# Attention scores as float32 matmuls on four groups of 32 rows, and an attention phase written out tile by tile

## The chip, the cores and the metric

The kernel runs on one core of one Trainium2 chip. The metric is the device time of one execution in microseconds (us). Three runs of the kernel before took 1276.45 us in the median (1274.9 to 1277.35).

## The reference, cut to what matters

Four batches of 1024 rows with 256 features pass through a cross-attention with 16 heads of 16 features against 77 context rows, and then through a feed-forward part with one shared and seven routed experts, of which each row takes two. The change touches the attention alone.

```python
def _L0_xattn_ref(x, context, context_mask, Wq, Wk, Wv, Wo):
    q = (x @ Wq).reshape(B, N, HEADS, hd).transpose(0, 2, 1, 3)      # x is layer-normed
    k = (context @ Wk).reshape(B, M, HEADS, hd).transpose(0, 2, 1, 3)
    v = (context @ Wv).reshape(B, M, HEADS, hd).transpose(0, 2, 1, 3)
    scores = jnp.einsum('bhid,bhjd->bhij', q, k) * scale
    scores = jnp.where(context_mask[:, None, None, :], scores, max_neg)
    attn = jax.nn.softmax(scores, axis=-1)
    out = jnp.einsum('bhij,bhjd->bhid', attn, v)
    return out.transpose(0, 2, 1, 3).reshape(B, N, DIM) @ Wo

x = x + _L0_xattn_ref(_layernorm(x), ctx_768, mask, Wq, Wk, Wv, Wo)
x = x + _L0_ffn_ref(_layernorm(x), ...)
```

## The kernel before, in words

The 4096 rows are 32 tiles of 128 rows, eight to a batch. The attention phase runs from about 32 to 305 us of the execution; the feed-forward part with the experts follows and is not changed.

The order of work is written out by hand. Every engine has a `step` function which is called once per tile; `tile(o)` in it is the tile that lies `o` places from the current one, and `has(o)` tells whether there is one. A step mixes the work of several tiles: scores of tile t, softmax and output of tile t-1, the second layer norm of t-2, the router's logits of t-3, and layer norm and queries of t+1. Engines meet only through semaphores, and each works through its own queue in order. Four steps are written out at the start, four stand in a loop that turns six times (`phase_a`), and the last are written out again.

For each tile the queries are transposed: `qT` has the 16 features of 8 heads on 128 partitions, in two halves. For the scores, the queries (`qT_hi`, `qT_lo`) and the keys are each held as a high and a low part in the single-pass float32 format, and a half's 8 x 77 scores are two times three matmuls of 308 columns: high x high, low x high, high x low (L532). For that the keys of a batch have been laid out as a block matrix, 128 rows by 8 x 77 columns, zero outside a head's own 16 rows (L233). VectorE does it for batch 0, and GpSimd for the other three in the steps of tiles 1 to 3, beside the value matrix (L228). VectorE makes the low part of the queries (L925).

A half's scores fill two banks, so that the two halves use banks 0 to 3. VectorE takes the maximum over the 77 keys (L914) and subtracts it (L916), ScalarE takes the exponential (L705), and TensorE transposes the probabilities in five blocks a half (L513) into banks 4 and 5, from which ScalarE copies three blocks and VectorE two (L921). TensorE multiplies them with the values (L523); column sums come with it, and VectorE normalises (L953, L955). The output is transposed (L544), copied by ScalarE (L701), projected (L618), and added to the input by VectorE (L937). Layer-norm statistics are VectorE's (L904, L907); GpSimd makes the deviation from them (L407 to L412), and ScalarE applies it (L712). Queries are L538, the router's logits L608.

Of the kernel before, what the change touches and what calls it, by code (L numbers as in the profile page):

```python
# [56 lines left out]
VCOLS = CH * HMAX * VW  # L57
ARENA = (UNROLL + 4) * D + KT * P + 2 * KT * SCP
# [17 lines left out]
def program(nc, x, ctx_w, mask, mask_t, experts, consts, token_no, pads, out):  # L76
# [5 lines left out]
    with ExitStack() as stack:  # L82
# [48 lines left out]
        smax = sb("smax", [P, KT, HH])  # L131
# [40 lines left out]
        qT_hi, qT_lo = (sb(n, [P, KT * P], F32R) for n in ("qT_hi", "qT_lo"))  # L172
        hids = [a[:].rearrange("p f n -> p (f n)") for a in (hid_hi, hid_lo)]
        km_hi, km_lo = (a[:, cut(0, KT * B * M)].rearrange("p (k n) -> p k n", k=KT) for a in hids)
        keys_hi, keys_lo = (w[1][:, cut(0, B * KT * SC)].rearrange("p (b k n) -> p b k n", b=B, k=KT) for w in (w_hi, w_lo))
# [22 lines left out]
        dv_valx, st_val, ld_valc, dv_vals, dv_parts, po_lay = (sem(n) for n in ("dv_valx", "st_val", "ld_valc", "dv_vals", "dv_parts", "po_lay"))  # L198
# [6 lines left out]
        pe_s, pe_pta, pe_ptb, pe_pv = (sems(n, 2) for n in ("pe_s", "pe_pta", "pe_ptb", "pe_pv"))  # L205
        ac_xnt, ac_qt, ac_ont, ac_x2t = (sem(n) for n in ("ac_xnt", "ac_qt", "ac_ont", "ac_x2t"))
        ac_exp, ac_pt = sems("ac_exp", 2), sems("ac_pt", 2)
        dv_max, dv_sub, dv_pt, dv_ql = sems("dv_max", 2), sems("dv_sub", 2), sems("dv_pt", 2), sem("dv_ql")
# [14 lines left out]
        def lay(eng, b, what, halves=range(KT)):  # L223


            for h in halves:
                if what == "values":
                    i = eng.tensor_tensor(vals[:, b, h, :].rearrange("p (c j w) -> p c j w", c=CH, j=HMAX),  # L228
                                          bc(val_c[:, b, h, :].rearrange("p (c w) -> p c w", c=CH), 2, HMAX),
                                          bc(valsel_s, 3, VW), ALU.mult)  # L230
                else:
                    for k_m, keys in ((km_hi, keys_hi), (km_lo, keys_lo)):
                        i = eng.tensor_tensor(keys[:, b, h, :].rearrange("p (h k) -> p h k", h=HH),  # L233
                                              bc(k_m[:, h, cut(b * M, M)].bitcast(F32), 1, HH), bc(head_s, 2, M), ALU.mult)
            return i
# [256 lines left out]
        def _(pe):  # L492
# [54 lines left out]
            def step(s, has, tile, batch):  # L547
# [51 lines left out]
                if has(1):  # L599
                    query(1).then_inc(pe_qp, 1)  # L600
# [590 lines left out]
```

## Time and profile before

| | |
|---|---|
| median of three runs | 1276.45 us |
| span of the profiled execution, first to last instruction | 1270.8 us |
| own time of the profiled execution beyond its span | not given by the page |
| TensorE matmul busy | 1208.5 us (95%) |
| TensorE weight load busy | 1179.7 us (93%) |
| VectorE busy | 637.2 us (50%) |
| ScalarE busy | 455.1 us (36%) |
| GpSimd busy | 372.5 us (29%) |

The busy shares are means over both phases. Matmuls are pipelined, and their ends are modelled, so the starts of successive matmuls or weight loads say how fast TensorE goes, and their durations don't. The names PE, PEld, DVE, ACT and POOL stand for TensorE's matmuls, TensorE's weight loads, VectorE, ScalarE and GpSimd. In a row in time, "x5" are five like instructions merged, and the bracket gives the idle time before them and what ended it.

### The profile page before, as it was taken

To read this page: it belongs to the slowest core of one execution; us is meant where nothing else is said; L and a number is where in the kernel's file an instruction comes from. 1 tells how busy PE (TensorE), PEld (TensorE's weight loads), DVE (VectorE), ACT (ScalarE), POOL (GpSimd) and SP (SyncE) were. 2 spreads that over 40 slices of the span, in tenths; PEclk is the share of its full clock that TensorE was granted. 3 is DMA by queue.
4 is the path that set the end of the run, shared out by engine and by line. 5 is a ranking of instruction groups with operands and counts; after the bars stand their busy time and mean duration, and the time that the engine had idled before them with its cause. 6 is when DMAs were issued, how large, how long until landed. Compare 5 with 4: busy or idle time off the path is not lost.

```text
span 1270.8 us, 26954 instructions
## 1 busy us (share of the span) xinstructions
PE 1208.5 (95%) x9771; PEld 1179.7 (93%) x9772; DVE 637.2 (50%) x1268; ACT 455.1 (36%) x836; POOL 372.5 (29%) x490
## 2 busy tenths in 40 slices
PE   5789999998999999999999999999999999999995
PEld 2689999997999999999999999999999999999995
DVE  4567777775663333334533635454436335533442
ACT  0345555554342322223322424342234223322221
POOL 0273333333027720000232332232223322332232
PEclk9899999998999999999999999999999999999998
DMA  5422112212352211111322243241122411221121
GB/s 93 136 68 62 59 61 66 66 62 71 126 145 31 50 50 50 41 33 50 125 33 33 34 129 119 35 129 30 23 33 33 128 25 29 33 33 21 29 33 17
DMA packets 69965, 77.03 MB, mean 61 GB/s; under 512 B 27932, under 2 KB 66332, under 8 KB 68892
## 3 DMA queue, kind: packets, MB, share of 16 engines
q1 hardware_dynamic: 52532, 37.63, 11.0%
q0 software_dynamic: 16160, 19.22, 9.3%
q10 hardware_dynamic: 1240, 19.75, 4.0%
q8 instruction: 20, 0.33, 0.1%
q14 instruction: 13, 0.11, 0.0%
HBM read 53.61 MB, written 23.19 MB: 60 GB/s over the span
## 4 chain that ended last, share of the span: by engine, by line
PE 82%; DVE 5%; DMA 5%; issue 4%; POOL 2%; SPq 1%; ACT 0%; POOLq 0%; DVEq 0%; ACTq 0%
PE ps L658 45%; PE ps L644 23%; PE ps L523 5%; PE ps L532 4%; PE ps L630 2%; PE ps L513 2%; DVE smax L914 2%; DMA out_rows<-arena,rows_s 2%; PE ps L544 1%; DMA arena<-xn_d 1%; DVE stat L904 1%; DVE arena L921 1%; PE ps L499 1%; DMA mask_k<-in_mask_t 1%; DMA val_d<-raw 1%
## 5 line engine op out<-in xcount | busy, mean ns | idle before, releaser
L658 PE MATMUL ps<-xT_hi,w_hi 128*128 128x256 f32 x1664 | 472.3, 284 | 0.6 <-DVE arena L1001 0.6
L658 PE MATMUL ps<-xT_lo,w_hi 128*128 128x256 f32 x1664 | 472.0, 284 | 0.0
L658 PE MATMUL ps<-xT_hi,w_lo 128*128 128x256 f32 x1664 | 471.9, 284 | 0.0
L658 PEld LDWEIGHTS ps<-xT_hi,w_hi 128*128 128x128 f32 x1664 | 320.7, 193 | 0.8 <-DVE arena L1001 0.8
L658 PEld LDWEIGHTS ps<-xT_lo,w_hi 128*128 128x128 f32 x1664 | 320.7, 193 | 0.0
L658 PEld LDWEIGHTS ps<-xT_hi,w_lo 128*128 128x128 f32 x1664 | 320.7, 193 | 0.0
L768 ACT ACTIVATE arena<-ps 128x512 f32<-128x512 f32 x208 | 124.2, 597 | 544.3 <-PE ps L658 542.3
L1001 DVE TENSOR_TENSOR arena<-arena,ps 128x512 f32<-128x512 f32 x208 | 142.9, 688 | 333.9 <-PE ps L658 331.5
L462 POOL DMA_INDIRECT out_rows<-arena,rows_s x74 | 120.6, 1630 | 429.5 <-DVE rows_s L1024 385.2
L644 PE MATMUL ps<-w_hi,hid_hi 128*128 128x256 f32 x832 | 240.4, 289 | 0.2 <-issue 0.2
L644 PE MATMUL ps<-w_lo,hid_hi 128*128 128x256 f32 x832 | 236.1, 284 | 0.0
L644 PE MATMUL ps<-w_hi,hid_lo 128*128 128x256 f32 x832 | 236.0, 284 | 0.0
L644 PEld LDWEIGHTS ps<-w_hi,hid_hi 128*128 128x128 f32 x832 | 160.3, 193 | 0.4 <-issue 0.4
L644 PEld LDWEIGHTS ps<-w_hi,hid_lo 128*128 128x128 f32 x832 | 160.5, 193 | 0.0
L644 PEld LDWEIGHTS ps<-w_lo,hid_hi 128*128 128x128 f32 x832 | 160.2, 193 | 0.0
L701 ACT ACTIVATE hid_hi<-arena 128x512 fp32r<-128x512 f32 x208 | 130.0, 625 | 59.8 <-DVE arena L1001 59.8
L995 DVE TENSOR_TENSOR hid_lo<-arena,hid_hi 128x512 fp32r<-128x512 f32 x208 | 142.8, 687 | 5.1
L473 POOL DMA_INDIRECT arena<-xn_d,slots_g x72 | 75.5, 1049 | 186.7 <-DMA slots_g<-table_d 151.6
L1023 DVE TENSOR_SCALAR arena<-ps,slots_m 128x256 f32<-128x256 f32 x72 | 31.5, 479 | 110.2 <-PE ps L644 101.7
L452 POOL DMA_INDIRECT table_d<-pay,pos x64 | 62.2, 972 | 77.0 <-DVE routes L1100 57.8
L523 PEld LDWEIGHTS ps<-vals,arena 128*128 128x128 f32 x640 | 75.4, 193 | 0.0
L523 PE MATMUL ps<-vals,arena 128*128 (+2 forms) x640 | 74.5, 273 | 0.0
(133 smaller groups left out, 1315.1 us busy)
## 6 DMA issues: line engine op xcount, KB each, us to landing
raw<-in_experts ACTq DMA_DIRECT2D x6, 3072.0 KB, 10.7
arena<-in_x SPq DMA_DIRECT2D x64, 128.0 KB, 2.1
raw<-in_experts SPq DMA_DIRECT2D x2, 3072.0 KB, 10.9
x_d<-x SPq DMA_DIRECT2D x32, 128.0 KB, 2.0
xn_d<-xn SPq DMA_DIRECT2D x32, 128.0 KB, 1.7
arena<-xn_d SPq DMA_DIRECT2D x16, 256.0 KB, 2.9
arena<-x_d SPq DMA_DIRECT2D x16, 256.0 KB, 2.9
out_rows<-arena SPq DMA_DIRECT2D x16, 256.0 KB
```

What stands on the lines that cost most here:

```text
L452: po.indirect_dma_start(out=table_d, out_offset=bass.IndirectOffsetOnAxis(ap=pos[:, k, t:t + 1], axis=0), in_=pay[:, k, t, :], in_offset=N ...
L462: po.indirect_dma_start(out=out, out_offset=bass.IndirectOffsetOnAxis(ap=rows_s[:, t:t + 1], axis=0), in_=y[:, t, :], in_offset=None, comp ...
L473: po.indirect_dma_start(out=xin[:, t, :], out_offset=None, in_=xn2_d, in_offset=bass.IndirectOffsetOnAxis(ap=slots_g[:, t, 0:1], axis=0)). ...
L523: i = mm(ps[:, M2, cut((half * HH + FIRST_HEAD[c]) * VW, n)], probT[:, half, cut(c * P, P)], of_batch(vals, batch, half, cut(c * HMAX * VW ...
L532: i = mm(ps[:, S0 + 2 * half + q, 0:n], a[:, cut(half * P, P)], of_batch(b, batch, half, cut(q * n, n)), start=k == 0, stop=k == 2)
L644: i = mm(ps[:, Y_BANK + t, 0:D], a[:, f, cut(t * P, P)], w[par][:, cut(o, D)], start=f == 0 and n == 0, stop=f == FT - 1 and n == 2)
L658: i = mm(ps[:, bank, cut(f * BLK, BLK)], w[par][:, cut(o, P)], a[:, k, :], start=k == 0 and n == 0, stop=k == KT - 1 and n == 2)
L701: return nc.scalar.activation(dst, src, ACT.Copy)
L768: nc.scalar.activation(gate[:, p % 2, :], ps[:, GATE + p % 2, :], ACT.Silu).then_inc(b_silu[p], 1)
L995: V.tensor_tensor(hid_lo[:, pair, :], hid[:, pair, :], hid_hi[:, pair, :].bitcast(F32), ALU.subtract).then_inc(b_hlo[p], 1)
L1001: V.tensor_tensor(hid[:, cut(2 * p, 2), :].rearrange("p f n -> p (f n)"), gate[:, p % 2, :], ps[:, UP + p % 2, :], ALU.mult).then_inc(b_h[ ...
L1023: V.tensor_scalar(y[:, t, :], ps[:, Y_BANK + t, 0:D], slots_m[:, t, 1:2].bitcast(F32), None, ALU.mult)
```

## The change: what it does

The scores are computed in plain float32. The queries are kept once, as `qT`. The keys are held as 128 rows by 2 x 77 columns for each half: partitions 32j to 32j + 31 carry the features of two heads, and a column block has zeros for the other head of the two. A score matmul takes 32 partitions of queries and keys and gives two heads, 154 columns. The four groups of 32 partitions write to four different banks, and both halves of a tile to the same four. All eight matmuls of a tile follow each other, and one semaphore tells of all of them; they wait until the subtraction of the tile before has read the banks.

VectorE then takes one maximum over all 16 heads and subtracts half by half. Its reciprocal and normalisation for the tile before now stand behind both subtractions. The low part of the queries is gone on VectorE, as is the layout of keys on GpSimd and VectorE; two multiplications with a parity column build all keys at once. ScalarE takes both exponentials before it copies the queries and the attention output. TensorE does both halves of the queries in one go, and the transposes of tile t+1 before the attention of t-1. The loop of four steps is written out, so all 32 tiles are straight code.

```diff
-        qT_hi, qT_lo = (sb(n, [P, KT * P], F32R) for n in ("qT_hi", "qT_lo"))
...
+        qT = sb("qT", [P, KT * P])
+        keys = sb("keys", [P, B, KT, 2 * M])
...
         def phase_a(eng, step, first, last, with_batch=False):
-            lo, hi = UNROLL, TILES - UNROLL
-            for i in range(first, lo):
-                peeled(step, i, with_batch)
-            with eng.Fori(lo // UNROLL, hi // UNROLL) as u:
...
-            for i in range(hi, last + 1):
+            for i in range(first, last + 1):
                 peeled(step, i, with_batch)
...
                     if tile(0) == 1:
-                        po.wait_ge(dv_parts, 1)
                         po.wait_ge(ld_valc, 16)
-                    lay(po, tile(0), "keys")
-                    lay(po, tile(0), "values").then_inc(po_lay, 1)
+                    lay_values(po, tile(0)).then_inc(po_lay, 1)
...
-            def score(half, batch):
-                n = SC // 2
-                for q in range(2):
-                    for k, (a, b) in enumerate(((qT_hi, keys_hi), (qT_lo, keys_hi), (qT_hi, keys_lo))):
-                        i = mm(ps[:, S0 + 2 * half + q, 0:n], a[:, cut(half * P, P)], of_batch(b, batch, half, cut(q * n, n)),
-                               start=k == 0, stop=k == 2)
-                i.then_inc(pe_s[half], 1)
+            def score(batch):
+                for half in range(KT):
+                    for j in range(RG):
+                        q = cut(j * RGP, RGP)
+                        k = keys[q, batch, half, :] if isinstance(batch, int) else keys[q, bass.ds(batch, 1), half, :]
+                        i = mm(ps[:, S0 + j, cut(half * 2 * M, 2 * M)], qT[q, cut(half * P, P)], k, start=True, stop=True)
+                i.then_inc(pe_s, 1)
...
+                    if has(-1):
+                        pe.wait_ge(dv_sub[1], tile(0))
+                    score(now)
...
-            def shift(half, n):
+            def shift(n):
+                scores = ps[:, cut(S0, RG), 0:KT * 2 * M].rearrange("p j (h k) -> p j h k", k=M)
+                dv.wait_ge(pe_s, n)
+                V.tensor_reduce(smax[:], scores, AX.X, ALU.max).then_inc(dv_max, 1)
+                dv.wait_ge(dv_max, n)
+                for half in range(KT):
+                    V.tensor_tensor(prob[:, half, 0:SC].rearrange("p (j h k) -> p j h k", j=RG, k=M),
+                                    scores[:, :, cut(2 * half, 2), :], bc(smax[:, :, cut(2 * half, 2)], 3, M),
+                                    ALU.subtract).then_inc(dv_sub[half], 1)
```

TensorE's queue before, from the transposes of the second layer norm to the attention: one half's scores.

```order
L544 MATMUL ps<-consts_s,xn 128x128 [waits dv_ql,ac_xn2]
L544 MATMUL ps<-consts_s,xn 128x128
L532 MATMUL ps<-w_hi,qT_hi 128x308 [waits dv_ql,ac_qt]
L532 MATMUL ps<-w_hi,qT_lo 128x308
L532 MATMUL ps<-w_lo,qT_hi 128x308
```

The same place in the changed kernel (lines have moved by about 20).

```order
L526 MATMUL ps<-consts_s,xn 128x128 [waits ac_qt,ac_xn2]
L526 MATMUL ps<-consts_s,xn 128x128
L514 MATMUL ps<-keys,qT 128x154 [waits dv_sub1,ac_qt]
L514 MATMUL ps<-keys,qT 128x154 x7
L526 MATMUL ps<-consts_s,arena 128x128 [waits ac_x2t,ac_xn]
L526 MATMUL ps<-consts_s,arena 128x128
```

Both halves' scores stand here now, behind a wait for the last subtraction (`dv_sub1`), and the transposes of the next tile's rows have moved up behind them.

TensorE's queue before, at the end of a tile, from the second half of the scores on.

```order
L532 MATMUL ps<-w_lo,qT_hi 128x308
L538 MATMUL ps<-arena,consts_s 128x128 [waits ac_xnt]
L538 MATMUL ps<-arena,consts_s 128x128
L513 MATMUL ps<-consts_s,arena 128x128 [waits ac_exp0]
L513 MATMUL ps<-consts_s,arena 128x128 x2
L544 MATMUL ps<-consts_s,att 128x128 [waits dv_norm]
L544 MATMUL ps<-consts_s,att 128x128
L538 MATMUL ps<-arena,consts_s 128x128 x2
L608 MATMUL ps<-consts_s,xn2T 128x7 [waits ac_x2t]
L608 MATMUL ps<-consts_s,xn2T 128x7
L513 MATMUL ps<-consts_s,arena 128x128 [waits ac_ont]
L513 MATMUL ps<-consts_s,arena 128x128
```

The end of a tile in the changed kernel.

```order
L520 MATMUL ps<-arena,consts_s 128x128 [waits ac_xnt]
L520 MATMUL ps<-arena,consts_s 128x128 x3
L493 MATMUL ps<-consts_s,arena 128x128 [waits ac_exp0]
L493 MATMUL ps<-consts_s,arena 128x128 x2
L526 MATMUL ps<-consts_s,att 128x128 [waits dv_norm]
L526 MATMUL ps<-consts_s,att 128x128
L585 MATMUL ps<-consts_s,xn2T 128x7 [waits ac_x2t]
L585 MATMUL ps<-consts_s,xn2T 128x7
L493 MATMUL ps<-consts_s,arena 128x128 [waits ac_ont]
L493 MATMUL ps<-consts_s,arena 128x128
```

The last two query matmuls stood between the transposes of the attention output (`att`) and the logits (`xn2T`); they have gone ahead of the transposes of the probabilities.

VectorE's queue before, from a tile's first maximum to the step's last copy.

```order
L914 TENSOR_REDUCE smax<-ps 128x8 [waits pe_s0]
L916 TENSOR_TENSOR arena<-ps,smax 128x616 [waits dv_max0]
L953 RECIPROCAL rsum<-ps 128x16 [waits pe_pv1]
L955 TENSOR_TENSOR att<-ps,rsum 128x256 [waits dv_rc]
L914 TENSOR_REDUCE smax<-ps 128x8 [waits pe_s1]
L916 TENSOR_TENSOR arena<-ps,smax 128x616 [waits dv_max1]
L904 BN_STATS stat<-arena 128x6 [waits ac_xn,ld_xa3]
L905 REGISTER_ALU
L907 BN_AGGR mv<-stat 128x2 [waits dv_bn1]
L925 TENSOR_TENSOR qT_lo<-ps,qT_hi 128x256 [waits ac_qt]
L921 COPY arena<-ps 128x256 [waits pe_ptb0]
```

The same stretch of VectorE's queue in the changed kernel.

```order
L890 TENSOR_REDUCE smax<-ps 128x16 [waits pe_s]
L893 TENSOR_TENSOR arena<-ps,smax 128x616 [waits dv_max]
L893 TENSOR_TENSOR arena<-ps,smax 128x616
L927 RECIPROCAL rsum<-ps 128x16 [waits pe_pv1]
L929 TENSOR_TENSOR att<-ps,rsum 128x256 [waits dv_rc]
L881 BN_STATS stat<-arena 128x6 [waits ac_xn,ld_xa3]
L884 BN_AGGR mv<-stat 128x2 [waits dv_bn1]
L899 COPY arena<-ps 128x256 [waits pe_ptb0]
```

The reciprocal and the product with it (`att`) have moved behind the second subtraction, and the low part of the queries is gone.

## Rows read from the trace of the kernel before

**Rows 1.** Stretches of 50 us: length, busy us of each engine, clock, DMA share, GB/s.

```profile
150.00:200.00 50.00, 48.80 (x394) 46.25 (x393) 39.10 (x92) 27.55 (x63) 18.70 (x50) 1.00 0.21 65
```

**Rows 2.** VectorE in one tile, in time: start, duration, engine, line, operands, count, idle time before.

```profile
206.06 0.42 DVE L937 TENSOR_TENSOR x<-ps,arena 128x256 f32<-128x256 f32 x1 [0.22 <-PE ps L618]
...
207.19 0.39 DVE L921 COPY arena<-ps 128x256 f32<-128x256 f32 x1
207.87 0.80 DVE L914 TENSOR_REDUCE smax<-ps 128x8 f32<-128x616 f32 x1 [0.29 <-PE ps L532]
208.70 0.80 DVE L916 TENSOR_TENSOR arena<-ps,smax 128x616 f32<-128x616 f32 x1
210.02 0.26 DVE L953 RECIPROCAL rsum<-ps 128x16 f32<-128x16 f32 x1 [0.52 <-PE ps L523]
210.32 0.42 DVE L955 TENSOR_TENSOR att<-ps,rsum 128x256 f32<-128x256 f32 x1
...
211.95 0.80 DVE L916 TENSOR_TENSOR arena<-ps,smax 128x616 f32<-128x616 f32 x1
212.67 0.42 DVE L904 BATCH_NORM_STATS2 stat<-arena 128x6 f32<-128x256 f32 x1
...
213.68 0.41 DVE L921 COPY arena<-ps 128x256 f32<-128x256 f32 x1
```

**Rows 3.** VectorE in time, near tile 1 and near tile 31.

```profile
48.41 0.80 DVE L914 TENSOR_REDUCE smax<-ps 128x8 f32<-128x616 f32 x1 [1.12 <-PE ps L532]
...
297.79 0.80 DVE L914 TENSOR_REDUCE smax<-ps 128x8 f32<-128x616 f32 x1
```

**Rows 4.** TensorE's weight loads in the same tile, in time.

```profile
205.95 0.53 PEld L513 LDWEIGHTS ps<-consts_s,arena 128*128 128x128 f32 x5 [0.57 <-ACT arena L705]
...
206.72 0.19 PEld L532 LDWEIGHTS ps<-w_hi,qT_hi 128*128 128x128 f32 x1
...
207.53 2.34 PEld L523 LDWEIGHTS ps<-vals,arena 128*128 128x128 f32 x20
209.71 0.29 PEld L544 LDWEIGHTS ps<-consts_s,arena 128*128 128x128 f32 x2
...
211.59 0.25 PEld L544 LDWEIGHTS ps<-consts_s,att 128*128 128x128 f32 x2
211.81 0.53 PEld L538 LDWEIGHTS ps<-arena,consts_s 128*128 128x128 f32 x4
212.25 0.53 PEld L608 LDWEIGHTS ps<-consts_s,xn2T 128*128 128x128 f32 x4
212.62 0.29 PEld L513 LDWEIGHTS ps<-consts_s,arena 128*128 128x128 f32 x2
212.88 0.73 PEld L618 LDWEIGHTS ps<-consts_s,attT 128*128 128x128 f32 x4
214.22 0.20 PEld L513 LDWEIGHTS ps<-consts_s,arena 128*128 128x128 f32 x2 [0.60 <-ACT arena L705]
```

**Rows 5.** TensorE's output projection: one tile in time; all, by line (busy us, mean ns).

```profile
212.99 1.03 PE L618 MATMUL ps<-consts_s,attT 128*128 128x256 f32 x4
...
L618 PE MATMUL ps<-consts_s,attT 128*128 128x256 f32 x116 | 29.8, 380 | 0.0
```

**Rows 6.** TensorE in the prologue, in time: weight loads that change shape, matmuls that don't.

```profile
20.16 0.50 PEld L504 LDWEIGHTS ps<-raw 64*128 64x128 f32 x2 [0.82 <-issue]
21.48 0.50 PEld L504 LDWEIGHTS ps<-raw 128*128 128x128 f32 x2 [0.82 <-issue]
...
33.14 0.46 PE L532 MATMUL ps<-w_lo,qT_hi 128*128 128x308 f32 x1
33.39 0.46 PE L532 MATMUL ps<-w_hi,qT_hi 128*128 128x308 f32 x1
```

**Rows 7.** ScalarE in the tile of rows 2, in time.

```profile
212.12 0.38 ACT L701 ACTIVATE attT<-ps 128x256 f32<-128x256 f32 x1 [0.86 <-PE ps L544]
```

**Rows 8.** GpSimd in time, laying out keys in tile 3.

```profile
74.35 1.23 POOL L233 TENSOR_TENSOR w_hi<-hid_hi,consts_s 128x616 fp32r<-128x616 f32 x1
```

More of the change, by code:

```diff
@@ L220, in program, with lay_values @@
         block = stack.enter_context(nc.Block())
[L223 to L234, printed above, removed]
+        def lay_values(eng, b):
+            for h in range(KT):
+                i = eng.tensor_tensor(vals[:, b, h, :].rearrange("p (c j w) -> p c j w", c=CH, j=HMAX),
+                                      bc(val_c[:, b, h, :].rearrange("p (c w) -> p c w", c=CH), 2, HMAX),
+                                      bc(valsel_s, 3, VW), ALU.mult)
             return i
@@ L557, in step @@
                     if has(0):
-                        pe.wait_ge(dv_ql, tile(0) + 1)
+                        pe.wait_ge(ac_qt, tile(0) + 1)
                     transpose_rows(ps[:, M1, 0:D], xn2[:, (s - LX) % 2, :]).then_inc(pe_x2t, 1)
@@ L562, in step @@
                     pe.wait_ge(ac_qt, tile(0) + 1)
-                    pe.wait_ge(dv_ql, tile(0) + 1)
-                    if not isinstance(now, int) and s == 0:
+                    if tile(0) % (N // P) == 0 and now:
                         pe.wait_ge(po_lay, now + 1)
@@ L568, in step @@
                         pe.wait_ge(dv_valx, 1)
-                    score(0, now)
+                    if has(-1):
+                        pe.wait_ge(dv_sub[1], tile(0))
+                    score(now)
+                if has(1):
+                    pe.wait_ge(ac_xn, tile(1) + 1)
+                    if has(-LX):
+                        pe.wait_ge(ac_x2t, tile(-LX) + 1)
+                    transpose_rows(ps[:, M1, 0:D], xn[:, (s + 1) % 2, :]).then_inc(pe_xt, 1)
                 if has(-1):
@@ L581, in step @@
                 if has(1):
-                    pe.wait_ge(ac_xn, tile(1) + 1)
-                    if has(-LX):
-                        pe.wait_ge(ac_x2t, tile(-LX) + 1)
-                    transpose_rows(ps[:, M1, 0:D], xn[:, (s + 1) % 2, :]).then_inc(pe_xt, 1)
-                if has(0):
-                    if isinstance(now, int) and tile(0) == 0:
-                        pe.wait_ge(dv_keys, 2)
-                    score(1, now)
-                if has(1):
                     pe.wait_ge(ac_xnt, tile(1) + 1)
-                    query(0)
+                    query()
                 if has(0):
@@ L724, in step @@
                     soften(0, tile(0) + 1)
+                if has(0):
+                    soften(1, tile(0) + 1)
+                if has(1):
+                    ac.wait_ge(pe_qp, tile(1) + 1)
+                    copy(qT[:], ps[:, M1, D:2 * D]).then_inc(ac_qt, 1)
                 if has(-1):
@@ L727, in step @@
                     copy(attT[:].rearrange("p k n -> p (k n)"), ps[:, T1, D:2 * D]).then_inc(ac_ont, 1)
-                if has(1):
-                    ac.wait_ge(pe_qp, tile(1) + 1)
-                    copy(qT_hi[:], ps[:, M1, D:2 * D]).then_inc(ac_qt, 1)
                 if has(0):
-                    soften(1, tile(0) + 1)
                     probs_a(0, tile(0) + 1)
@@ L948, in step @@
                 if has(0):
-                    shift(0, tile(0) + 1)
+                    shift(tile(0) + 1)
                 if has(-1):
@@ L956, in step @@
                                     bc(rsum[:], 2, HD), ALU.mult).then_inc(dv_norm, 1)
-                if has(0):
-                    shift(1, tile(0) + 1)
                 if has(2):
@@ L966, in step @@
                     key_values()
-                if has(1):
-                    queries_low(tile(1) + 1)
                 if has(0):
```

60 lines of the change are left out of this document (20 added, 40 removed).

## The prediction, made before the result was known

> **What bounds the kernel now.** I read the stretches first, to see which engine is full in the attention phase. Of 50 us TensorE is busy for 48.80, at a granted clock of 1.00, its level of 2.4 GHz; VectorE for 39.10 [rows 1]. The 32 tiles of this phase follow each other at 8.17 us: the first maximum of a tile starts at 207.87 and that of the 11th tile after it at 297.79, and 89.92/11 = 8.17 [rows 2, 3]. So what a tile costs counts once per tile, and the feed-forward part behind 300 us is not touched. Then I read the weight loads of one tile in order [rows 4]; they run one ahead of the matmuls, so their starts show where TensorE stands. From 205.95 (the transposes of the second half's probabilities) to 212.88 (the output projection) there is no hole. The projection is two matmuls in the program and four records in the trace: a float32 matmul goes through the array twice, as a high and a low part. Their spacing is (1.03 - 0.38)/3 = 0.217 us for 256 columns [rows 5], so TensorE is through at 212.88 + 0.87 = 213.75 and waits 0.47 us until 214.22. What it waits for is VectorE's copy, which starts at 213.68, takes 0.41 and is seen by TensorE 0.13 later; the bracket of the row at 214.22 names ScalarE's exponential, but the copy ends last [rows 2, 4]. The bound is therefore 7.80 us of TensorE and 0.47 us of a chain through VectorE, which starts at the second half's scores. A faster score alone can't be counted one to one: the chain has to be followed again in the new order.
>
> **The change: TensorE's own work.** Removed are 2 x 6 score matmuls of 308 columns in the single-pass format. One half takes 207.53 - 206.72 = 0.81 us [rows 4], both 1.62; what is left of TensorE's tile is 7.80 - 1.62 = 6.18. Added are 8 float32 matmuls of 154 columns on 32 rows each, that is 16 records and 16 weight loads. A record of 154 columns is 0.217 x 154/256 = 0.130 us [rows 5]. Weight loads have a floor of their own: 20 of them before very narrow matmuls take 209.71 - 207.53 = 2.18, so 0.109 each [rows 4]. No row of the trace shows two row groups at work at once, so the stream W is bounded from both sides:
> - nothing side by side: 16 x 0.130 = 2.09 us;
> - matmuls side by side, weight loads one after another: 16 x 0.109 = 1.74;
> - neighbours side by side. The low part of a group must follow its high part on the same rows, but the next group's high part can run beside it. So each group adds one record: (8 + 1) x 0.130 = 1.17;
> - all four groups side by side: 4 x 0.130 = 0.52.
> I take 1.17, because the order of issue (high, low, next group) allows just this, and because the low part's load of 0.109 fits under the 0.130 of its high part, as weight loads lie under matmuls everywhere in [rows 4].
> The Trainium skill (TensorE: Matmul & The Clock Gate, Part 3, "The mechanism") says that matmuls on different row groups start about 4 ns apart and that matmuls never overtake each other. No run here shows this yet. Its measured factor for four row groups, 3.07, would make 2.09/3.07 = 0.68 us, an estimate which falls into the fourth case below.
>
> **The cost of changing the array's shape.** In the prologue the kernel alternates 128-row and 64-row float32 matmuls of 308 columns, at the lower clock level. Each pair of records takes 21.48 - 20.16 = 1.32 us [rows 6], while 308 columns alone take 33.39 - 33.14 = 0.25 there [rows 6]; a pair in two passes each would be 4 x 0.255 = 1.02. So each change costs 0.30 at half clock, the weight load no longer hidden included. I take half of it, 0.15, at full clock (0 if it is all hidden, 0.30 if clock does not help), twice a tile: 0.30. The scores then occupy W + 0.30 = 1.47 against 1.62: TensorE itself wins almost nothing.
> The Trainium skill (TensorEngine Tiling (Array Packing), "Key Properties") states that changing the tiling mode drains TensorE, which speaks against this change; the 0.30 of [rows 6] agrees. A reader of the side-by-side rule alone would count 2.09 - 0.52 and miss these 0.30.
>
> **The chain in the new order.** Let P be the time when TensorE has passed the projection.
> - P to the start s of the maximum: transposes 206.72 - 205.95 = 0.77, entering the 32-row shape 0.15, W, and the reduction starts 0.34 after the last matmul starts (207.53 to 207.87 [rows 2, 4]), of whose stream 0.13 is in W: 0.77 + 0.15 + W + 0.21 = 1.13 + W. VectorE itself is free for it 1.52 after its sum x1 begins (206.06 to 207.19, plus 0.39), and that sum begins 206.06 - 205.95 + 0.47 = 0.58 after P; so not before P + 2.10.
> - s to the transposes of the attention output. Before, the normalisation stood between the halves, in a wait that cost nothing; now it stands behind both. One reduction of 1232 elements: 256 elements take 0.42 and 616 take 0.80 [rows 2], 1.05 ns each, so 0.80 + 0.65 = 1.45 (bounds 1.40 and 1.60, twice the old one) and 0.03 gap; two subtractions, each followed 0.72 later as 211.95 is by 212.67; reciprocal 0.30; product 0.42; and 0.08 until TensorE sees it (between nothing and the 0.13 above): 1.48 + 1.44 + 0.30 + 0.42 + 0.08 = 3.72. TensorE's own way there is transposes, attention and queries: 211.59 - 207.53 - 0.81 + 0.44 = 3.69 behind the scores and 0.15 of shape change before them, measured from a point 0.21 before s, so 3.63: it is ready just before VectorE.
> - These transposes to P of the next tile. Before, the second half of the queries (212.25 - 211.81 = 0.44) filled the time in which ScalarE copies their result; it has been moved forward. The copy starts 212.12 - 211.59 = 0.53 behind, takes 0.38 [rows 4, 7] and is seen 0.06 later: 0.97. TensorE has only 0.22 + 0.37 of work for this, a new hole of 0.38. Then 0.26 and 0.87: together 2.10.
> Sum: 1.13 + W + 3.72 + 2.10 = 6.95 + W, with W = 1.17 a period of 8.12 us.
> Queued behind the longer VectorE stretch are the statistics of tile t+2 and the copy at the step's end; both are ready by s + 4.6 and s + 5.6, before P at s + 5.8, so the old hole of 0.47 is gone, and the low part of the queries (0.39) that led to it. The new wait of the scores for the subtraction of the tile before costs nothing: that ends at s + 3.0, and the scores come at s + 6.7. What VectorE saves is thus spent at the two new places.
>
> **The start of the phase.** From the maximum of tile 1 at 48.41 to that of tile 20 at 207.87 are 19 periods of 8.39, 0.22 too many each, 4.1 us in all [rows 2, 3]. There GpSimd lays out keys of a batch, four operations of 1.23 us [rows 8] ahead of the row statistics that ScalarE needs. They go; I count all 4.1 (a little may be the clock's rise; bound 2). The earlier readiness of batch 0's keys brings nothing: the first maximum waits for the values' DMA. Writing out the loop adds no work; the gaps at loop turns aren't visible in the period. The fetch of more instructions I count at nothing.
>
> **Sum.** Thirty periods from tile 1 to tile 31 take 297.79 - 48.41 = 249.4 now, and 30 x 8.12 = 243.6 then: -5.8 us. The profiled span is 1270.8; the page gives no time around it, the median of the runs is 1276.45, so 5.65 are added to every span: 1270.6.
>
> **Rivals.**
> - Loads one after another, W = 1.74: period 8.69, 260.7 for thirty, +11.3: 1288. For it: the floor of 0.109 holds at every narrow matmul [rows 4]. Against: other rows of the array could be loaded at once.
> - The slower side: row groups do not overlap at all, so that the change doesn't do what it says; W = 2.09, period 9.04, 271.2, +21.8: 1298. Its place is the scores of each tile, its price 0.92 us against my W. It decides from W = 1.36 on, where 6.95 + W passes 249.4/30 = 8.31. For it: no row shows overlap; against: nothing either.
> - Everything side by side, W = 0.52: then VectorE sets s, and 2.10 + 3.72 + 2.10 makes a period of 7.92, 237.6, -11.8: 1264.6. This is a floor: no faster score brings more, since sum, statistics, maximum, subtractions, normalisation, ScalarE's copy and projection form a ring.
>
> **How the numbers follow.** Mine 0.40, serial loads 0.18, no overlap 0.22, all overlap 0.13; 0.07 for something unseen, such as instruction fetch, to either side. My own case holds within 3 us either way (0.1 us in the period); 0.2% is 2.6 us, about what can be told from no change, and it comes out faster by more than that with four fifths of its chance. Faster: 0.32 + 0.13 + 0.02 = 0.47; the same 0.07; slower 0.18 + 0.22 + 0.06 = 0.46. The range reaches from 1261, below full overlap, to 1298, the case without any. My case's own range is 1267 to 1274.
>
> **What would show it.** Starts of score records: neighbours' pairs together and 0.13 per group if I am right; 0.11 or 0.13 from record to record for the slow rivals. A hole of about 0.4 us before the last transposes of probabilities, released by ScalarE's copy; the hole at the tile's start gone; periods of tiles 1 to 4 like the others. A period that is not near 6.95 + W would say that my chain is wrong even where W is right.

## The result and the profile after

The changed kernel takes 1258.5 us in the median of four runs (1256.5 to 1260.84), the kernel before 1276.9 beside it; the ratio is 0.9861, with a 95% interval of 0.9838 to 0.9884. The forecast was 1270.6, so its direction was right, and 18.4 us were won where 5.8 had been forecast. The time lies 2.5 us below the range's lower end of 1261.

The profile after, page: the counters that answer to the table of before.

```profile
span 1259.0 us, 26416 instructions
PE 1194.6 (95%) x9899; PEld 1154.0 (92%) x9900; DVE 613.4 (49%) x1201; ACT 457.4 (36%) x836; POOL 359.9 (29%) x478
...
q8 instruction: 31, 0.51, 0.2%
```

TensorE is busy for 14 us less and VectorE for 24 us less. The shares say nothing of the cause: none is more than one point from that before.

One tile of the changed kernel, all engines in time (the answer to [rows 2, 4, 7]; PE are matmuls, PEld weight loads).

```profile
200.95 0.59 PEld L493 LDWEIGHTS ps<-consts_s,arena 128*128 128x128 f32 x5
...
201.48 0.42 DVE L911 TENSOR_TENSOR x<-ps,arena 128x256 f32<-128x256 f32 x1 [0.64 <-PE ps L595]
201.94 0.58 PEld L514 LDWEIGHTS ps<-keys,qT 32*128 32x128 f32 x16 [0.17 <-issue]
201.94 0.81 PE L514 MATMUL ps<-keys,qT 32*128 32x154 f32 x16
...
202.62 0.39 DVE L899 COPY arena<-ps 128x256 f32<-128x256 f32 x1
202.67 0.20 PEld L526 LDWEIGHTS ps<-consts_s,arena 128*128 128x128 f32 x2 [0.16 <-issue]
...
202.93 1.43 DVE L890 TENSOR_REDUCE smax<-ps 128x16 f32<-128x1232 f32 x1
...
205.07 0.97 PEld L520 LDWEIGHTS ps<-arena,consts_s 128*128 128x128 f32 x8
...
206.10 0.42 DVE L929 TENSOR_TENSOR att<-ps,rsum 128x256 f32<-128x256 f32 x1
...
206.58 0.20 PEld L526 LDWEIGHTS ps<-consts_s,att 128*128 128x128 f32 x2 [0.25 <-DVE att L929]
...
207.05 0.38 ACT L678 ACTIVATE attT<-ps 128x256 f32<-128x256 f32 x1
...
207.49 0.20 PEld L493 LDWEIGHTS ps<-consts_s,arena 128*128 128x128 f32 x2 [0.22 <-ACT attT L678]
...
207.66 0.73 PEld L595 LDWEIGHTS ps<-consts_s,attT 128*128 128x128 f32 x4
...
208.50 0.59 PEld L493 LDWEIGHTS ps<-consts_s,arena 128*128 128x128 f32 x5
```

A tile takes 208.50 - 200.95 = 7.55 us, against 8.17. The 16 score records take 0.81 us from the first one's start to the last one's end, and 202.67 - 201.94 = 0.73 from their first load to the next shape's; before, the six records of one half took 0.81 and both halves 1.62 [rows 4]. The reduction at 202.93 has no bracket: VectorE did not wait for the scores, it came from its copy. The last transposes of probabilities at 207.49 wait for ScalarE's copy, as forecast; the hole of 0.47 at the start of the tile [rows 2, 4] is gone. The two changes of the array's shape, to matmuls of 32 rows and back to 128, show as 0.17 and 0.16 of "issue" at 201.94 and 202.67.

VectorE in time, the maxima of tiles 1, 2 and 31 of the changed kernel (the answer to [rows 3]).

```profile
48.02 1.44 DVE L890 TENSOR_REDUCE smax<-ps 128x16 f32<-128x1232 f32 x1 [0.95 <-PE ps L514]
...
59.01 1.43 DVE L890 TENSOR_REDUCE smax<-ps 128x16 f32<-128x1232 f32 x1
...
278.43 1.43 DVE L890 TENSOR_REDUCE smax<-ps 128x16 f32<-128x1232 f32 x1
```

The thirty periods take 230.4 us instead of 249.4: 19.0 less, which accounts for the whole gain of 18.4 within the spread of the runs. Thirty times 7.55 would be 226.5. Of the 3.9 beyond it, 3.4 lie in the first period, 10.99 us long.

In every run with a span, the time is about 1.8 us above it (1260.84 and 1259.0 here). The profiled execution of before with its span of 1270.8 would thus be a run of about 1272.6, quicker than all four on record beside the change, and the 5.65 us that the prediction added to a span mixed this 1.8 with the spread between runs. Spans of two profiles differ by some us in the unchanged feed-forward part (the trace before has 973.0 us from the last tile's first maximum to its end, the one after 980.6, experiment 1 975.5), so the places below are compared by periods and starts, the totals by medians.

### The profile page after: what moved, and what is told of

It reads as the page before. It is cut to its first block, busy times and chain, and to the rows that moved or that the text cites. A ratio compares the mean times of both kernels' runs of the same rounds, so it can differ in the third digit from the quotient of the medians.

```text
span 1259.0 us, 26416 instructions
## 1 busy us (share of the span) xinstructions
PE 1194.6 (95%) x9899; PEld 1154.0 (92%) x9900; DVE 613.4 (49%) x1201; ACT 457.4 (36%) x836; POOL 359.9 (29%) x478
## 4 chain that ended last, share of the span: by engine, by line
PE 88%; DMA 4%; DVE 2%; issue 2%; ACT 2%; SPq 1%; POOL 0%; POOLq 0%; ACTq 0%; DVEq 0%
PE ps L635 45%; PE ps L621 23%; PE ps L503 5%; PE ps L493 3%; PE ps L526 2%; PE ps L520 2%; PE ps L595 2%; PE ps L607 2%; PE ps L514 2%; DMA arena<-xn_d 1%; ACT attT L678 1%; DMA mask_k<-in_mask_t 1%; PE ps L479 1%; DMA val_d<-raw 1%; DVE w_lo L1011 1%
## 5 line engine op out<-in xcount | busy, mean ns | idle before, releaser
L503 PE MATMUL ps<-vals,arena 128*128 128x34 f32 (+1 forms) x640 | 76.5, 277 | 0.1
```

The source lines that it names most:

```text
L503: i = mm(ps[:, M2, cut((half * HH + FIRST_HEAD[c]) * VW, n)], probT[:, half, cut(c * P, P)], of_batch(vals, batch, half, cut(c * HMAX * VW ...
```

## The experiments

### 1. Both halves of a group in a row

```diff
-                for half in range(KT):
-                    for j in range(RG):
+                for j in range(RG):
+                    for half in range(KT):
                         q = cut(j * RGP, RGP)
```

> The changed kernel with the two loops of the scores swapped: both halves of one 32-row group follow each other, then the next group. Theory A (records run side by side only where neighbours in the queue stand on different row groups, and starts never overtake): four records of one group stand in a row, only the last of them overlaps with the next group, so the stream is 16 x 0.13 - 3 x 0.13 = 1.69 us instead of 0.52; 1.17 more, less some 0.14 us for which TensorE is ahead of VectorE, so a period of 8.6 instead of 7.55 us and a time of about 1290. Rival B (each row group has its own stream, whatever the order in the queue): stream 0.52, period 7.55, time 1258.5.

Measured: 1257.26 us, ratio 0.9849 (0.981 to 0.9888); period 7.55. Rival B. TensorE in this kernel, matmuls and weight loads in time:

```profile
201.57 0.83 PE L514 MATMUL ps<-keys,qT 32*128 32x154 f32 x16
...
201.57 0.60 PEld L514 LDWEIGHTS ps<-keys,qT 32*128 32x128 f32 x16 [0.17 <-issue]
```

The block is 0.83 long, as before 0.81. How many score records are under way in short stretches says how they start; for the changed kernel (stretch, length, busy us and records of matmuls, the same of weight loads, clock, DMA share, GB/s):

```profile
201.94:202.00 0.06, 0.06 (x4) 0.06 (x4) 1.00 0.83 256
202.00:202.14 0.14, 0.14 (x4) 0.14 (x8) 1.00 0.31 95
```

And with the halves of a group in a row:

```profile
201.57:201.63 0.06, 0.06 (x4) 0.06 (x4) 1.00 0.91 290
201.63:201.77 0.14, 0.14 (x4) 0.14 (x8) 1.00 0.35 110
```

In both, four matmuls are under way in the first 60 ns and weights for the next four are loaded beside them. The start times in the two traces say the same: the 16 records come in fours, whose first records start 0.24, 0.13 and 0.13 us apart in both kernels; within a four the starts lie 7 ns apart in the changed kernel and 13 ns here. A record does not name its rows, so that each four has one record of every row group is concluded: two records of one group would have to follow each other, 0.13 apart. The order in which the program lists the matmuls did not limit them.

### 2. The same matmuls on all 128 rows

```diff
-                        k = keys[q, batch, half, :] if isinstance(batch, int) else keys[q, bass.ds(batch, 1), half, :]
-                        i = mm(ps[:, S0 + j, cut(half * 2 * M, 2 * M)], qT[q, cut(half * P, P)], k, start=True, stop=True)
+                        k = keys[:, batch, half, :]
+                        i = mm(ps[:, S0 + j, cut(half * 2 * M, 2 * M)], qT[:, cut(half * P, P)], k, start=True, stop=True)
```

> The changed kernel with the same eight float32 matmuls of 154 columns, but each on all 128 rows of queries and keys, so that no row groups exist and the array's shape does not change. It leaves out the separation of the heads: each group's scores are sums over all eight heads of a half. Theory A (the gain is the row groups side by side): 16 records of 0.13 = 2.09 us one after another; against a score block of 0.73 now that is 1.36 more, less 0.14 of slack: period 8.75, time about 1296. Theory C (a float32 record of 154 columns is itself shorter than 0.13, and row groups give little): period under 8.0, time under 1273.

Measured: period 8.77 us, where 8.75 was expected by theory A. In this kernel, TensorE's weight loads around a score block, in time:

```profile
203.49 0.59 PEld L493 LDWEIGHTS ps<-consts_s,arena 128*128 128x128 f32 x5
...
204.27 2.14 PEld L514 LDWEIGHTS ps<-keys,qT 128*128 128x128 f32 x16
206.35 0.27 PEld L526 LDWEIGHTS ps<-consts_s,arena 128*128 128x128 f32 x2
```

VectorE behind it, in time:

```profile
206.68 1.44 DVE L890 TENSOR_REDUCE smax<-ps 128x16 f32<-128x1232 f32 x1 [1.13 <-PE ps L514]
```

From 204.27 to 206.35 are 2.08 us for 16 records, 0.130 each, the very value of the prediction; side by side they take 4 x 0.130 = 0.52. VectorE waits 1.13 us for them in each tile. Here the gain of the row groups is shown alone, less the two changes of shape that only they need: 8.77 - 7.55 = 1.22 us a tile. Without them the new kernel would be slower than the old one, 8.77 against 8.17. The total, 1280.35 us, says nothing on the scores: the other sums go on into the router, and the feed-forward part has another amount of work. In this trace 964.0 us follow the last maximum, in the changed kernel's 980.6.

### 3. The kernel before with its loop written out

```diff
-            with eng.Fori(lo // UNROLL, hi // UNROLL) as u:
...
+            for i in range(first, last + 1):
                 peeled(step, i, with_batch)
```

> The kernel before with only its loop written out (32 tiles of straight code), all else as it was. Theory: nothing on the path, period 8.17 to 8.19, time 1276.9 within 1. Rival 1: loop turns and register work cost something, up to 0.1 us a tile: 1274. Rival 2: fetching more instructions stalls an engine now and then: 1278 to 1280.

Measured: 1278.71 us beside 1278.64 for the kernel before in the same group of runs, ratio 1.0013 (0.9993 to 1.0033). No difference. The writing-out is not where the gain is from. A loop with row groups was not run, so what a loop would do to the changed kernel stays open.

### 4. Work for TensorE while it waits in the first tile

```diff
+                if has(0) and not has(-1):
+                    for _ in range(20):
+                        mm(ps[:, M2, 0:D], wq_s[:, 0, 0:P], wq_s[:, 0, :], start=True, stop=True)
                 if has(0):
                     pe.wait_ge(ac_exp[0], tile(0) + 1)
```

> The changed kernel with 20 matmuls more (128 x 256 float32, into a bank that is not yet used) on TensorE in the first tile, while it waits for the first probabilities. Theory: the step from tile 1's maximum (48.0) to tile 2's (59.0) takes 11.0 us because TensorE runs at 1.2 GHz in it after idling from about 33 to 43 us; kept busy it is at 2.4 GHz, the step takes 7.6 to 8.4, and the time falls by 3 to 4 us to about 1255. Rival: that step waits for something else (values from DMA, GpSimd): no change, 1258.5.

Measured: 1253.35 us, ratio 0.9796 (0.9753 to 0.9839), 5 us less than the changed kernel. VectorE in time in this kernel, the maxima of tiles 0, 1 and 2:

```profile
39.62 1.44 DVE L893 TENSOR_REDUCE smax<-ps 128x16 f32<-128x1232 f32 x1
...
45.68 1.44 DVE L893 TENSOR_REDUCE smax<-ps 128x16 f32<-128x1232 f32 x1 [0.34 <-PE ps L514]
...
53.12 1.43 DVE L893 TENSOR_REDUCE smax<-ps 128x16 f32<-128x1232 f32 x1
```

And its weight loads for the attention of tile 0:

```profile
45.71 2.31 PEld L503 LDWEIGHTS ps<-vals,arena 128*128 128x128 f32 x20
```

Weight loads of the changed kernel in the same place, in time:

```profile
46.53 1.03 PEld L514 LDWEIGHTS ps<-keys,qT 32*128 32x128 f32 x16 [0.33 <-issue]
47.87 0.29 PEld L526 LDWEIGHTS ps<-consts_s,arena 128*128 128x128 f32 x2 [0.31 <-issue]
48.15 4.39 PEld L503 LDWEIGHTS ps<-vals,arena 128*128 128x128 f32 x20
52.41 1.83 PEld L520 LDWEIGHTS ps<-arena,consts_s 128*128 128x128 f32 x8
```

And of the kernel before, the same 20 loads:

```profile
47.91 2.93 PEld L523 LDWEIGHTS ps<-vals,arena 128*128 128x128 f32 x20
```

4.39 against 2.31: TensorE is at half speed, the level of 1.2 GHz, to the end of the block, and the eight loads behind it still take 1.83 instead of the 0.97 of a later tile (at 205.07). In the kernel before, the speed comes back within its block of 2.93; stretches of it (length, busy us of each engine, clock, DMA share, GB/s):

```profile
46.00:48.00 2.00, 2.00 (x10) 2.00 (x10) 0.42 (x1) 0.49 (x1) 0.00 (x0) 0.50 1.00 430
48.00:50.00 2.00, 2.00 (x15) 2.00 (x14) 1.56 (x2) 0.00 (x0) 0.00 (x0) 0.71 0.91 344
50.00:52.00 2.00, 2.00 (x18) 2.00 (x18) 0.73 (x3) 0.75 (x2) 0.00 (x0) 1.00 0.30 102
```

In the changed kernel TensorE has less to do with the first scores, stands still from 33.8 to 43.37 us (before: from 36.4 to 42.27), and stays slow for most of the step from tile 1 to tile 2. The same stretch column of the changed kernel prints a clock of 1.00:

```profile
48.00:56.00 8.00, 7.61 (x35) 7.20 (x35) 4.15 (x7) 2.55 (x6) 1.41 (x4) 1.00 0.33 124
```

Here the records' own lengths are against that column. This trace's first clock record begins at 56.27 us, with 1.00, and the column prints 1.00 where there is no record; the lengths say half speed up to about there. The experiment bears the lengths out: with the 20 matmuls before them the same loads take half. The period from tile 1 to 2 falls from 10.99 to 53.12 - 45.68 = 7.44, the one from tile 0 to 1 from 48.02 - 40.30 = 7.72 to 45.68 - 39.62 = 6.06. These two are 5.2 us together, which is what the time falls by.

### 5 to 7. Three other orders of the same work

5 moves the normalisation between the two subtractions (`between` is the old block of reciprocal and product), and on ScalarE the second half's exponential and the copy of the queries behind the copy of the attention output:

```diff
                 for half in range(KT):
...
+                    if half == 0:
+                        between()
```

> The changed kernel with VectorE's reciprocal and normalisation moved between the two subtractions, and ScalarE's queue as: first exponential, copy of the attention output, second exponential, copy of probabilities, copy of queries. Theory (the period of 7.55 is a ring through VectorE: sum, statistics, maximum, both subtractions, normalisation, TensorE's transposes, ScalarE's copy, projection): the normalised output is ready 0.4 earlier, before TensorE comes for it, so the hole of 0.25 goes; a hole of some 0.2 opens at the tile's start, where ScalarE's copy is now late. Period 7.34, time about 1252. Rival (TensorE's own work is the bound, as the chain of waits prints it): the moved normalisation changes nothing, 7.55, 1258.5.

6 splits the queries again, and ScalarE copies them behind the attention output:

```diff
                 if has(-1):
                     pe.wait_ge(dv_norm, tile(-1) + 1)
                     transpose_rows(ps[:, T1, D:2 * D], att[:]).then_inc(pe_ot, 1)
+                if has(1):
+                    query(1).then_inc(pe_qp, 1)
```

> The changed kernel with the second half of the queries' matmuls back between the transposes of the attention output and the logits, where the kernel before had them, and ScalarE copying the attention output before the queries. Theory (ring through VectorE): TensorE only waits longer for the normalised output, 0.69 instead of 0.25, and the 0.22 hole behind ScalarE's copy is filled; the ring keeps its length, and TensorE's work behind the transposes is now 0.05 to 0.1 longer than the copy: 7.55 to 7.62, 1258 to 1261. Rival (the hole of 0.22 that the change opened costs its face value): 7.33, 1252.

7 does both, with the copy of the queries on VectorE:

```diff
+                if has(1):
+                    dv.wait_ge(pe_qp, tile(1) + 1)
+                    V.tensor_copy(qT[:], ps[:, M1, D:2 * D]).then_inc(ac_qt, 1)
                 if has(0):
                     probs_b(0, tile(0) + 1)
```

> Both of these together, and the copy of the queries moved from ScalarE to VectorE, behind the statistics. Theory: with the ring shorter, the filled hole counts too; TensorE's own work of 7.08 becomes the bound, or ScalarE, which has 5.1 us of work and two normalisations before the next copies: period 7.13 to 7.35, time 1246 to 1252. Rival: both holes were covered by something else, period above 7.45.

Measured: 1258.88 us (ratio 0.9873, 0.9825 to 0.9922), 1264.65 (0.9891, 0.9867 to 0.9915) and 1261.7 (0.9881, 0.9855 to 0.9908), with periods of 7.67, 7.70 and, in the third, no single one: mostly 7.45 or 7.67, with five tiles of 9.1 among them, 7.91 in the mean of thirty. None is faster than the change; I had expected 7.34, 7.55 to 7.62, and 7.13 to 7.35. Each closes a hole that it aims at and opens another. One weight load of 6:

```profile
207.90 0.31 PEld L493 LDWEIGHTS ps<-consts_s,arena 128*128 128x128 f32 x3 [0.39 <-ACT arena L683]
```

With half of the queries gone from ahead of them, the transposes of the first half's probabilities come 0.39 before ScalarE's exponential; I had looked at the wait behind it only. ScalarE and TensorE of 7 in time:

```profile
200.00 0.47 ACT L679 ACTIVATE arena<-ps 128x384 f32<-128x384 f32 x1
...
200.37 0.37 ACT L679 ACTIVATE xn2T<-ps 128x256 f32<-128x256 f32 x1
...
200.89 0.41 PE L525 MATMUL ps<-consts_s,arena 128*128 128x128 f32 x2 [0.43 <-ACT xn2T L679]
```

Here TensorE stands 0.43 us behind its scores, until ScalarE has made two copies that now stand later in its row. The same wait is 0.20 in 5, and nothing in the changed kernel. The five long tiles have another cause. Two stretches of 7 around the first of them (length, busy us of PE, PEld, DVE, ACT and POOL, clock, DMA share, GB/s):

```profile
96.70:100.10 3.40, 2.97 (x31) 2.96 (x28) 2.75 (x5) 1.43 (x4) 1.06 (x4) 1.00 0.38 118
100.10:103.50 3.40, 3.40 (x18) 3.39 (x17) 2.12 (x6) 1.91 (x5) 1.15 (x4) 0.50 0.00 0
```

The clock stands at 0.50 for 3.4 us here, and again near 124, 148, 172 and 226 us. A tile with such a stretch takes 9.12 where its neighbours take 7.45, so the five cost some 8 us of this execution; the changed kernel has none from 57 to 281 us. What the other runs of 7 had isn't known, as only one was profiled. So 7's time does not say what its order of work is worth by itself; experiment 10 comes nearer to it.

That the moved normalisation bought nothing by itself fits the rival's forecast of no gain; but the period did not stay at 7.55 either, it rose, so 5 does not tell a ring through VectorE from TensorE's own work as the bound.

### 8. GpSimd's old load put back

```diff
                         po.wait_ge(ld_valc, 16)
+                        po.wait_ge(dv_keys, 1)
+                    for h in range(KT):
+                        for dst in (w_hi[1], w_lo[1]):
+                            po.tensor_tensor(dst[:, cut(h * SC, SC)].rearrange("p (h k) -> p h k", h=HH),
+                                             bc(keys[:, tile(0), h, 0:M], 1, HH), bc(head_s, 2, M), ALU.mult)
                     lay_values(po, tile(0)).then_inc(po_lay, 1)
```

> The changed kernel with four GpSimd operations of 1.23 us put back in each of the steps of tiles 1 to 3, of the size of the old key layout, writing to a place that nothing reads. Theory of the prediction: they delay the row statistics and cost 4 us over the first tiles, 1262.5. Rival: with the old periods of 8.4 and 10 there they cost at most in two of the three steps: 2 us, 1260.5; or nothing, as GpSimd has slack: 1258.5.

Measured: 1262.18 us, ratio 0.987 (0.9851 to 0.9889), 3.4 to 3.7 more than the changed kernel in its two sets of runs (1258.5 and 1258.75). In the profile the periods after tile 3's, 4's and 5's maximum are 8.59, 9.72 and 11.48 instead of 7.56, 7.55 and 7.72. The last has another cause. Stretches of this kernel (length, busy us of PE, PEld, DVE, ACT and POOL, clock, DMA share, GB/s):

```profile
78.00:86.00 8.00, 5.73 (x55) 4.87 (x55) 4.31 (x11) 3.70 (x8) 6.91 (x16) 1.00 0.15 44
86.00:90.00 4.00, 4.00 (x28) 4.00 (x27) 2.69 (x7) 1.81 (x3) 0.38 (x2) 0.69 0.14 49
90.00:94.00 4.00, 4.00 (x18) 3.73 (x18) 0.57 (x2) 2.12 (x5) 1.93 (x5) 0.50 0.04 16
```

After 8 us in which TensorE was busy for 5.73 only, its clock fell to 0.50, for 6.8 us from 87.5 on, although the load on GpSimd had ended. In this execution the holes are thus paid for twice. But it was the slowest of the four, 1268.41, and the others took 1260.37 to 1263.44: the two periods before it, 8.59 and 9.72, are 3.2 us too long together, about what the median lost, and the 3.8 us of the third are likely missing from the other runs. They were not profiled.

### 9. The scores issued twice

```diff
+                        i = mm(ps[:, S0 + j, cut(half * 2 * M, 2 * M)], qT[q, cut(half * P, P)], k, start=True, stop=True)
+                for half in range(KT):
+                    for j in range(RG):
+                        q = cut(j * RGP, RGP)
+                        k = keys[q, batch, half, :]
                         i = mm(ps[:, S0 + j, cut(half * 2 * M, 2 * M)], qT[q, cut(half * P, P)], k, start=True, stop=True)
                 i.then_inc(pe_s, 1)
```

> The changed kernel with the eight score matmuls issued twice over (the same results again). Theory (four groups side by side at 0.13 per record; VectorE the bound by 0.14 us, as the first maximum starts without a wait): 0.52 more of stream, 0.38 more of period: 7.93, time about 1270. Rival (TensorE's own work is the bound already): 0.52 more, 8.07, 1274. Were the records one after another it would be 2 us more, 9.5 and 1317.

Measured: 1268.58 us, ratio 0.9932 (0.9912 to 0.9952); period 7.97, 0.42 more. VectorE before and at a maximum in this kernel, in time, and TensorE's loads of the two blocks:

```profile
202.82 0.39 DVE L904 COPY arena<-ps 128x256 f32<-128x256 f32 x1
...
203.53 1.44 DVE L895 TENSOR_REDUCE smax<-ps 128x16 f32<-128x1232 f32 x1 [0.32 <-PE ps L519]
```

```profile
201.15 0.59 PEld L493 LDWEIGHTS ps<-consts_s,arena 128*128 128x128 f32 x5
...
202.13 0.58 PEld L514 LDWEIGHTS ps<-keys,qT 32*128 32x128 f32 x16 [0.17 <-issue]
202.63 0.60 PEld L519 LDWEIGHTS ps<-keys,qT 32*128 32x128 f32 x16
203.39 0.20 PEld L531 LDWEIGHTS ps<-consts_s,arena 128*128 128x128 f32 x2 [0.16 <-issue]
```

The two blocks take 203.39 - 202.13 = 1.26 us, one takes 0.73: the second adds 0.53, so W is the 0.52 of four streams side by side. In the period it costs 0.42: some 0.1 were free, because VectorE was the later one. Now it waits, 0.32. This and the missing bracket at 202.93 above show the bound at the maximum: VectorE's row of operations, with TensorE 0.1 behind.

### 10 and 11. One more order, and the best version

10 takes 7 and moves the transposes of the next rows between the two halves of the attention:

```diff
                     attend(0, before)
+                if has(1):
+                    pe.wait_ge(ac_xn, tile(1) + 1)
...
+                    transpose_rows(ps[:, M1, 0:D], xn[:, (s + 1) % 2, :]).then_inc(pe_xt, 1)
```

> The reordered kernel of the third of the reorderings (normalisation between the subtractions, queries split, copy of the queries on VectorE), in which TensorE now stood for 0.64 us before the transposes of the next tile's rows, because ScalarE's copy of the second layer norm was late behind a normalisation. Here these transposes move between the two halves of the attention, and that normalisation behind the copy. Theory: with the last hole gone TensorE's own work of 7.08 us bounds the tile, period 7.1 to 7.3, time 1246 to 1251. Rival: ScalarE, with 5.1 us of work in a row of waits, is late at another place, period 7.5 to 7.7, time 1258 to 1262.

> The same with the 20 matmuls more in the first tile, which had brought 5 us. Theory: the two do not touch each other, 5 us less than the run before it: 1241 to 1246. Rival: tile 2 then waits for something else and 2 to 3 us are left of it.

Measured: 10 takes 1256.57 us, ratio 0.9843 (0.9814 to 0.9872), period 7.45; 11 takes 1251.62, ratio 0.9799 (0.9771 to 0.9827). TensorE now waits 0.39 for ScalarE's exponential instead (two rows of its loads, 10):

```profile
203.24 0.31 PEld L493 LDWEIGHTS ps<-consts_s,arena 128*128 128x128 f32 x3 [0.39 <-ACT arena L684]
...
206.63 0.58 PEld L514 LDWEIGHTS ps<-keys,qT 32*128 32x128 f32 x16 [0.16 <-issue]
```

0.10 us a tile is all that the moves bring together, and the medians of 10 and of the change don't differ clearly. What pays is the work in the first tile: 5 us in 4 and 5 us in 11. Experiments 4 and 11 can't be told apart; both beat the change and the kernel before.

### 12. The change once more

> The changed kernel once more, beside the others on the same chip, for the differences between runs. All theories: 1257 to 1260, period 7.55, the last maximum near 278 us.

Measured: 1258.75 us, ratio 0.9852 (0.9825 to 0.9879), period 7.55, last maximum at 278.20.

## Why the prediction was wrong, point by point

**The stream W, the step that failed.** I took 1.17 us, since "the order of issue (high, low, next group) allows just this". Experiment 1 shows that this order does not bind: with the halves of a group in a row, which should have made it worse, nothing changes. Each row group works through its own records; four groups with four records of 0.130 each take 0.52, the value that I had listed last. With W = 0.52 my own sum gives the last rival's 1264.6, inside the range; that the time lies below the range is the next point. (The high and the low part are my names for the two records that a float32 matmul leaves; no run shows what each holds.)

The size of a record was right (experiment 2: 0.130). The cost of the 32-row shape was set a little low. Experiment 2, where the maximum waits for full-height scores, takes 206.68 - 203.49 = 3.19 us from the start of a tile to it, 1.11 beside its stream of 2.08; experiment 9, where it waits for two side-by-side blocks, takes 203.53 - 201.15 = 2.38, 1.34 beside its 2 x 0.52. The entry into the shape is the difference, 0.23, and leaving it takes the 0.73 - 0.52 = 0.21 that the block lasts beyond its stream; 0.15 was forecast for each. The Trainium skill (TensorE: Matmul & The Clock Gate, Part 3, "The mechanism") has matmuls on different row groups start about 4 ns apart. The traces show the same thing with other numbers, 7 ns in the changed kernel and 13 in experiment 1; I gave the case a chance of 0.13 only. That matmuls never overtake each other, which I took from the same place, does not fit experiment 1: by it the period would have been 8.6 us, theory A, and it is 7.55. The factor of 3.07 for four row groups that the prediction quotes lies between two readings of the traces: 2.08/0.52 = 4.0 for the stream, and 2.08/0.73 = 2.8 for the block up to the next shape.

**The ring.** With W = 0.52 I had a period of 7.92 as a floor; it is 7.55. The row of steps was right, and its three stretches were each a little large. P to the maximum: 202.93 - 200.95 = 1.98 for 2.10. Maximum to the transposes: 206.58 - 202.93 = 3.65 for 3.72 (the reduction took 1.43, forecast 1.45). Transposes to the next P: 208.50 - 206.58 = 1.92 for 2.10; of this the transposes of the probabilities cost 0.17 for 0.26, and ScalarE's copy comes 0.47 behind instead of 0.53. These 0.37 us a tile are 11 us in all, more than the distance between my case and that rival. They are the reason why the time fell out of the range: I had put 1261 just below the floor's 1264.6, and gave the floor's own terms no room. The measured periods alone would have brought 1253.5; the long first period and a tile of 7.93 gave 3.9 back, and the rest to 1258.5 is within the spread of the runs. For the case that I forecast the same measured terms give 1.34 + 1.17 + 3.65 + 1.92 = 8.08, near the 8.12 of the prediction: there a first term that was too small hid the others.

**The holes.** The new hole behind ScalarE's copy was forecast as 0.38 and is 0.22. The old one at the tile's start is gone. I had written of the ring: "This is a floor: no faster score brings more". Experiment 9 bears this out for the scores, as TensorE already had some 0.1 us to spare. It is no floor for another order of the same work: experiment 10 reached 7.45.

**The start of the phase.** The removed layout of keys was counted as 4.1 us. In the changed kernel the periods after the maxima of tiles 2 to 4 are 7.44, 7.56 and 7.55, so the excess there is gone; experiment 8 puts a load of its size back and loses 3.4 to 3.7. The term was right. That the clock can add to such a hole, as in the profiled execution of 8, I had not thought of. What I missed is the opposite sign beside it: the change thins out TensorE's work in the first tiles, and the first period of 10.99 costs 3.4 us over 7.55; in the kernel before, 56.83 - 48.41 = 8.42, it cost 0.25 over 8.17. Experiment 4 shows it and gives it back, with 1.7 us more from the period before.

**The written-out loop and the values' DMA.** Both at nothing, and nothing they are (experiment 3; the first maximum follows VectorE's layout of the values in both kernels, 40.30 behind 39.63 and, before, 39.84 behind 39.16). A statistics step of VectorE waits 0.53 instead of 0.16 once, near 112 us, and its tile takes 7.93; it is there again in experiments 1, 4, 8 and 12. Whether fetching instructions is behind it was only supposed: the page counts 31 packets of instructions for 20, and no run tells it apart. The kernel before with its loop written out counts 30 and has no such tile, so the number alone does not make it.

**The signs.** The rivals that were slower had 0.40 of the chance. Neither mechanism occurs; experiment 2 shows what the second of them would have cost, 8.77 us a tile.

## What to carry to other kernels

A chain that is followed step by step gives the order of the limits well, but its terms can all err to one side, as here: when a range hangs on a floor, the floor needs an interval as well. Small contractions belong on separate row groups (here each had a bank of its own; a shared one was not tried), and neither of the two orders in the queue was better; then the gain ends where the next engine's row of operations begins, and issuing the cheap block twice is a quick way to measure how near that is. Look at what an edit takes from TensorE while it is waiting for something else: work removed there can cost the clock of the next microseconds.

## What the hardware showed beyond expectation

- Float32 matmuls on four groups of 32 rows run as four streams: 16 records of 154 columns in 0.52 us instead of 2.08, with the weight loads as well in parallel (16 in 0.58 us, where full-height loads need 0.109 each).
- Entering and leaving the 32-row shape leaves a hole of 0.16 to 0.17 us at 2.4 GHz, twice a tile, and of 0.33 and 0.31 where TensorE is at half speed (the rows at 46.53 and 47.87 in experiment 4).
- One maximum over 1232 elements instead of two over 616 saves 0.17 us of VectorE: 1.43 for 2 x 0.80.
- TensorE fell to 1.2 GHz in the middle of the phase: for 6.8 us after 8 us with 5.73 busy (experiment 8), and five times for 3.4 us in experiment 7, the first time after 3.4 us with 2.97 busy; each of the five cost its tile 1.7 us.
- The clock column prints 1.00 for a stretch that has no clock record: so for 48 to 56 us of the changed kernel, where 20 weight loads take 4.39 us instead of 2.31. The distance between weight loads is the check.
